# An attention block with graph mask: c's transfers ahead of the next keys, one load of x at the beginning, and interleaved stack rows

## What was changed

The c rows of a batch's first group are sent ahead of the next batch's first keys instead of behind them. The second half of x of batch 2 is loaded at the beginning, into tiles of o that are free until then, and no longer in step 0. The three parts of the split operands are written to rows n, n+3, n+6, ... instead of to three blocks of 32 rows; queries and keys alike, so that the products meet as before. The second half of the layer-norm add moves from slot 9 to slot 10, and GpSimd's addition of beta waits for the c column of the same batch.

```diff
         def x_tiles(b, h):
-            return o[:, 2:4, :] if b == 0 and h == 1 else x_raw[:, :, :]
+            return o[:, 2 - b:4 - b, :] if b in (0, 2) and h == 1 else x_raw[:, :, :]
         def x_ready(b, h):
-            return (x_late, 16) if b == 0 and h == 1 else (x_loaded, 16 * h + 16 if b == 0 else upto(32, b, 16 * h))
+            if b in (0, 2) and h == 1:
+                return x_late, 16 + 8 * b
+            return x_loaded, 16 * h + 16 if b == 0 else upto(32, b, 16 * h) - (16 if b > 2 else 0)
...
+            sp.wait_ge(x_late, 16)
+            sp.dma_start(o[:, 0:2, :], x_v[2][:, 2:4, :]).then_inc(x_late, 16)
             sp.wait_ge(ones_made, 1)
...
-                if live(b):
+                if live(b) and (b, h) != (2, 1):
                     free, biased = ahead(sp, upto(T, b, 2 * h)), ahead(sp, upto(2, b, h))
...
-                        sp.dma_start(stack[n * HD:(n + 1) * HD, g * J:(g + 1) * J, :].bitcast(f32),
+                        sp.dma_start(stack[n:KS:3, g * J:(g + 1) * J, :].bitcast(f32),
                                      part[:, which, :].bitcast(f32)).then_inc(done, 16)
...
                 load_stack(minus(i, -1), 0, 0)
+                load_c(i, 0)
                 load_stack(minus(i, -1), 0, 1)
-                load_c(i, 0)
                 load_x(minus(i, -3), 0)
...
-                    act.dma_start((q_stack, k_stack)[which][parity(b)][2 * HD:3 * HD, g * J:(g + 1) * J, :].bitcast(f32),
+                    act.dma_start((q_stack, k_stack)[which][parity(b)][2:KS:3, g * J:(g + 1) * J, :].bitcast(f32),
...
-                    if s in ((5, 7) if i == B else (8, 9)):
-                        ln2_add(back, s // 6 if i == B else s - 8)
+                    if s in ((5, 7) if i == B else (8, 10)):
+                        ln2_add(back, s // 6 if i == B else s // 2 - 4)
...
                     wait(pool, ln2_step, upto(LN2_STEPS, minus(b, 2), 16 + 4 * h))
+                    pool.wait_ge(c_step, upto(3 * G, b, 3))
```

## The computation

```python
# x: 16 batches of 512 nodes x 256, adj: 512 x 512
norm_adj = adj * deg_inv_sqrt[:, None] * deg_inv_sqrt[None, :]
gcn = norm_adj @ (x @ w_gcn) + b_gcn
x = layernorm(x + gcn)
q, k, v = split(x @ w_qkv)                       # 8 heads of 32
attn = softmax(where(adj == 0, -inf, q @ k.T * 32 ** -0.5))
o = (attn @ v) @ w_proj + b_proj
att = o + layernorm(o) * ln_gamma + ln_beta
out = layernorm(x + att)
```

## Baseline

| what | before |
|---|---|
| median of three runs | 948.19 us (948.03 to 949.5) |
| profiled execution, its own time | 947.77 us |
| span of the profile | 946.0 us |
| TensorE matmuls busy | 866.4 us, 92% |
| VectorE busy | 777.4 us, 82% |
| ScalarE busy | 756.1 us, 80% |
| GpSimd busy | 133.4 us, 14% |
| q_stack<-c_rows, issue to landing | 2.7 us median, 64 issues |
| k_stack<-stage_hi, issue to landing | 7.5 us median, 64 issues |
| x_raw<-in_x, issue to landing | 3.6 us median, 31 issues |

### Profiler output for the unedited kernel

The page is one execution under the profiler, slowest core; times in us unless marked ns, Lnnn a source line. Parts: engine busy times, 40 slices in busy tenths (PEclk is TensorE's granted clock), DMA queues, the critical chain, the costliest instruction groups (busy, mean ns, idle before and its releaser), DMA issues. The chain is left out here.

```text
span 946.0 us, 15588 instructions
## 1 busy us (share of the span) xinstructions
PE 866.4 (92%) x4684; PEld 556.8 (59%) x4684; DVE 777.4 (82%) x2384; ACT 756.1 (80%) x1875; POOL 133.4 (14%) x114
## 2 busy tenths in 40 slices
PE   5766999999999999999999999999999999979893
PEld 4654656666575666656575666657565665646341
DVE  6675777888889898888989888888989889786865
ACT  4155898888888888888889898888888888888971
POOL 4101010111112021111102011111102111111111
PEclk9987999999999999999999999999999999999997
DMA  5458445273656536274555627265653627355001
GB/s 158 60 72 115 68 67 80 45 104 58 79 90 85 95 52 102 40 105 76 79 91 76 102 43 107 46 90 91 79 91 59 103 43 89 58 69 90 2 24 45
DMA packets 49187, 71.59 MB, mean 76 GB/s; under 512 B 5328, under 2 KB 23760, under 8 KB 49104
## 3 DMA queue, kind: packets, MB, share of 16 engines
q1 hardware_dynamic: 48816, 70.08, 48.2%
q10 hardware_dynamic: 288, 0.52, 0.5%
HBM read 11.27 MB, written 8.39 MB: 21 GB/s over the span
## 5 line engine op out<-in xcount | busy, mean ns | idle before, releaser
L603 ACT ACTIVATE neg_s<-neg_s,neg_max 128x512 f32<-128x512 f32 x512 | 369.8, 724 | 84.2 <-DVE neg_max L801 82.4
L801 DVE CUSTOM_DVE_ANT_0 neg_s<-ps,negmask 128x512 f32<-128x512 f32 x512 | 332.7, 685 | 59.0 <-issue 32.7
L595 ACT ACTIVATE pt<-ps 128x512 f32<-128x512 f32 x512 | 275.1, 593 | 18.0 <-PE ps L482 17.8
L482 PE MATMUL ps<-q_stack,k_stack 98*128 98x512 f32 x512 | 269.1, 583 | 8.6 <-DMA q_stack<-c_rows 8.4
L478 PE MATMUL ps<-negmask_t,ident_b 128*128 128x512 bf16 x512 | 200.2, 391 | 9.0 <-ACT pt L595 9.0
L458 PE MATMUL ps<-k_stack,q_stack 96*128 96x512 f32 x512 | 177.2, 416 | 24.8 <-DVE c_rows L791 10.7
L458 PEld LDWEIGHTS ps<-k_stack,q_stack 96*128 96x128 f32 x512 | 98.6, 193 | 65.5 <-DVE neg_max L801 20.4
L495 PE MATMUL ps<-pt,v 128*32 128x512 f32 x1024 | 124.0, 602 | 0.0
L478 PEld LDWEIGHTS ps<-negmask_t,ident_b 128*128 128x128 bf16 x512 | 49.5, 97 | 125.6 <-issue 72.1
L482 PEld LDWEIGHTS ps<-q_stack,k_stack 98*128 98x128 f32 x512 | 102.9, 201 | 12.6 <-issue 11.9
L603 ACT ACTIVATION_READ_ACCUMULATOR neg_s<-neg_s,neg_max 128x1 f32 x512 | 101.2, 198 | 0.0
(11 more groups left out here) (102 smaller groups left out, 1416.1 us busy)
## 6 DMA issues: line engine op xcount, KB each, us to landing
k_stack<-stage_hi SPq DMA_DIRECT2D x64, 256.0 KB, 7.5
q_stack<-stage_hi SPq DMA_DIRECT2D x63, 256.0 KB, 5.3
q_stack<-stage_lo SPq DMA_DIRECT2D x32, 256.0 KB, 5.6
x_raw<-in_x SPq DMA_DIRECT2D x31, 256.0 KB, 3.6
k_stack<-stage_lo SPq DMA_DIRECT2D x31, 256.0 KB, 9.7
out<-o SPq DMA_DIRECT2D x15, 512.0 KB, 6.0
pt<-in_adj SPq DMA_DIRECT2D x2, 512.0 KB, 4.3
q_stack<-c_rows SPq DMA_DIRECT2D x64, 8.0 KB, 2.7
```

What stands on the lines that cost most here:

```text
L482: nc.tensor.matmul(ps[:, bank, :], k_stack[parity(b)][0:KC, h, m * P:(m + 1) * P], q_stack[parity(b)][0:KC, h, :], start=False, stop=True) ...
L595: nc.scalar.activation(pt[:, (b * UNITS + u) % PT_RING, n, :], ps[:, st_bank(u, n)[0], :], ACT.Exp).then_inc(p_exp, 1)
L603: nc.scalar.activation(neg_s[:, (b * TILES + k) % MS_RING, :], neg_s[:, (b * TILES + k) % MS_RING, :], ACT.Exp, bias=neg_max[:, parity(b), ...
L801: nc.vector.tensor_tensor_reduce(out=neg_s[:, (b * TILES + k) % MS_RING, :], in0=ps[:, SA + (k if k < 4 else k + 1 if k < 20 else k + 2) % ...
```

## Expected

TensorE, busy 92% of the span, was taken as the bound outside the fill. Nine tenths of 10.7, three quarters of 8.4 and 1 make about 17 us gained, 2 us return: 933 us, range 926 to 942 us.

## Measured

Run time went down by 3.3%.

The changed kernel takes 918.24 us (median of six runs, 917.55 to 920.04) against 948.85 us for the kernel before on the same chips: a ratio of 0.9671, with a 95% interval of 0.9651 to 0.9692. It is 3.3% faster.

What follows compares the result with a forecast made beforehand.

Steps and rivals of the forecast that it cites:

- The start, of which about 1 us was counted: Fill: interleaved rows and early x of batch 2 touch the 4.1 us wait for first keys; about 1 us gained.
- c's longest wait, 3.9 us, at three quarters of its length: TensorE's 7 waits for c's transfer, 8.4 us in all, longest 3.9 us; three quarters of the 8.4 counted as gain.
- The copy of c, 0.78 us late in each batch: TensorE's 14 waits, 10.7 us, for VectorE's copy of transposed c; with the add behind it, nine tenths go.
- c lands in time ahead of the keys, and the keys have time: Copy some 1.5 us earlier, no three 256 KB key transfers ahead: c lands before needed; keys wanted only next step.
- About 2 us come back as waits for the row maxima: Loss set against the gains: 2 us return as waits for the row maxima.
- GpSimd's addition holds up VectorE's subtraction: Subtraction ending c's column, 1.14 us, overlaps GpSimd's beta addition; starting that later gives VectorE about 1 us, off the path.
- The strongest way to the other side, slower transfers from interleaved rows: Stack transfers half again as long, first key wait doubles, second c late: about 953 us; slower by over 0.2%: chance 0.04.

## Afterwards

### Why the prediction was right in direction and too small

The forecast was 933 us, at least 926; the kernel takes 918.2. **The main cause of the gain is that the transfers that TensorE waits for, the first keys themselves and what is queued behind the stacks of keys and queries, land sooner.** Writing the stacked parts to every third row does that, and it alone took the kernel from 949.6 to 928.5 us, 21 of the 31 us. For c's transfer, sending c ahead of the keys does it too; together with the moved layer-norm add that gave 924.1 us. Moving the add, with GpSimd's wait, gave nothing alone (949.6 us); on top of the rows it gave another 10 us (918.2 us).

*The start, of which about 1 us was counted: the step that failed.* The prediction gave the interleaved rows and the early x together about 1 us, of the 4.1 us wait for the first keys, without a reason for so little, and c's longest wait, 3.9 us, at three quarters of its length: some 4 us for the fill. The stretch up to batch 2 gave 15.5 us, and the rows alone gave 15.7 us there: 6.4 us of the 15.5 lie up to the first transpose of c, 6.8 between the first and the second, 2.3 behind that.

Two things were missed. First, the waits in the fill cost more than they last, since TensorE's clock falls behind them. In the kernel before, the wait for the first keys and the stretch behind it; then the window from the first transpose of c to the second, cut at the wait for c (start and end, length, the busy time with the number of instructions of TensorE, of its weight loads, of VectorE, ScalarE and GpSimd, the granted clock, the share of the transfer engines, GB/s):

```profile
48.50:52.70 4.20, 0.07 (x2) 0.06 (x1) 1.53 (x4) 0.00 (x0) 0.00 (x0) 0.79 1.01 134
52.70:57.80 5.10, 5.10 (x20) 4.72 (x21) 3.32 (x14) 2.15 (x6) 1.28 (x1) 0.50 0.00 0
...
84.60:93.10 8.50, 4.56 (x19) 3.02 (x17) 3.53 (x12) 4.97 (x14) 0.00 (x0) 0.93 1.03 128
93.10:98.80 5.70, 5.64 (x13) 3.66 (x13) 1.91 (x5) 2.55 (x6) 0.00 (x0) 0.51 0.00 0
98.80:114.60 15.80, 15.80 (x100) 11.61 (x100) 12.57 (x40) 13.72 (x36) 1.29 (x1) 1.00 0.70 99
```

and, from its timeline, matmuls there:

```profile
87.46 0.39 PE L359 MATMUL ps<-at_hi,x_hi 128*128 128x512 f32 x1
87.70 0.40 PE L359 MATMUL ps<-at_hi,x_lo 128*128 128x512 f32 x1
...
93.16 0.77 PE L482 MATMUL ps<-q_stack,k_stack 98*128 98x512 f32 x1 [3.91 <-DMA q_stack<-c_rows]
...
96.31 0.63 PE L327 MATMUL ps<-yt_lo,wq_hi 128*128 128x512 f32 x1
96.73 0.63 PE L327 MATMUL ps<-yt_hi,wq_hi 128*128 128x512 f32 x1
```

While TensorE stands 3.91 us, the transfer engines are busy all the time (1.03); for the 5.7 us behind the wait the granted clock is 0.51, the lower level of 1.2 GHz, and neighbouring matmuls of 512 columns start 0.42 us apart instead of 0.24. By these spacings some 2.4 of the 5.7 us are lost, so the wait costs about 3.9 + 2.4 = 6.3 us (an estimate). In the same way the 4.1 us wait for the first keys is followed by 5.1 us at 0.50; with the rows alone changed, that wait is gone and the granted clock is 1.00 all the way from 40 to 60 us. After the change the same two transposes of c are 23.2 us apart instead of 30.0:

```profile
78.20:101.40 23.20, 23.14 (x131) 16.68 (x130) 17.99 (x55) 20.77 (x54) 2.68 (x3) 1.00 0.49 115
```

Second, a late load of x in the fill was not looked for. The kernel before shows it, and what TensorE waits for behind it:

```profile
72.78 1.45 DVE L720 TENSOR_SCALAR x_hi<-x_raw,d_inv 128x256 fp32r<-128x256 f32 x1 [2.48 <-DMA x_raw<-in_x]
...
76.30 1.40 PE L458 MATMUL ps<-k_stack,q_stack 96*128 96x512 f32 x2 [3.46 <-DVE neg_max L801]
```

VectorE stands 2.5 us for the load, and TensorE then 3.5 us for the next row maximum. Loading that half of x early, alone, was worth 3.4 us (946.0 us for the kernel); it is worth nothing measurable beside the interleaved rows, which bring that load in time too.

*The copy of c, 0.78 us late in each batch: right sum, wrong reason.* The prediction said that putting the layer-norm add behind the copy removes nine tenths of 10.7 us. Where the add is moved and c's transfer is also freed from the queue, it does: the loop gave 1.17 us a batch (12.9 us in 11 batches, where the two waits came to 11.0). But the wait was worth nothing by itself. With the add moved alone, the copy came 1.6 us sooner after its transpose, and TensorE's waits for c's transfer rose from 8.4 to 21.8 us. The copy and the queue were two steps of one chain, on which TensorE waits further down; adding their waits as if each could be taken away by itself was luck, and it held because the change shortened both.

*c lands in time ahead of the keys, and the keys have time: right.* After the change no wait for c's transfer is left, and none for keys.

*About 2 us come back as waits for the row maxima: at another place, and somewhat more.* The waits for the row maxima fell; it is the exponentials on ScalarE for which TensorE waits 12.6 us instead of 9.0, 3.6 us more.

*GpSimd's addition holds up VectorE's subtraction: right.* The 32 subtractions fell from 19.1 to 5.6 us. That was worth no time by itself: the kernel with only the moved add and this wait was no faster. The two were not run apart, so what the wait adds beside the rows stays open.

*The strongest way to the other side, slower transfers from interleaved rows: the opposite happened.* The keys' high part landed after 3.6 us instead of 7.5.

Between profiled runs the fill's first stretch varies: up to the first transpose of c it took 84.6 us before, and 81.5 and 85.9 us in two kernels (c's place with the moved add, and the moved add alone) that differ from it hardly at all up to there: the first matmul on the keys, at 52.7 us before, came at 51.8 and 54.2. The three kernels with interleaved rows got there after 75.8 to 78.2 us, ahead of all others. Differences of 2 to 3 us between fills are therefore not explained here, the 2.3 us between the whole change and the kernel with only the rows and the moved add among them.

### What to carry to other kernels

In this kernel a short transfer that an engine waits for was only as quick as the queue ahead of it (two of 8 KB landed after 1.8 us in the median, and after 5.9 us behind three of 256 KB with the add moved alone). So before moving its producer, look at what was issued in front of it and whether the transfer engines are busy at that time; an earlier producer alone may only turn one wait into another. When two waits lie on one chain, test their causes together and apart before adding them up. And weigh waits of several microseconds in the fill above their length, by the granted clock of the stretch behind them.

### What the runs showed of the hardware

Transfers of 256 KB into 32 neighbouring rows landed after 7.5 us (keys' high part, median; 5.6 us where they were issued behind c), and into every third row of 96 after 3.6 to 3.9 us, at the same number of packets and bytes; the share of the transfer engines' time fell from 48.2% to 30.8% by the rows alone. The Trainium skill, page "SBUF — State Buffer", section "Door 1: The DMA port swizzle (why `[64,N]` ≈ `[32,N]`)", says that the partition number picks one of 16 ports and that a block of 32 rows reaches only 8 of them. By that rule rows spread over 96 partitions reach all 16, and the traces agree in direction; how much the rule would give was not worked out, and no run here tells the ports from another effect of the spacing.

A subtraction of 128 x 16 elements on VectorE took 1.14 us beside GpSimd's addition and 0.17 us without it. The same page, section "Who interferes with whom", says that a VectorE instruction with two inputs in SBUF contends with a GpSimd instruction that reads SBUF, and that the ports they share are locked for one of them at a time; the trace agrees, for the addition ran from 406.53 us for 1.29 us and the subtraction, started at 406.71, ended at 407.85.

After a wait of 3.9 us TensorE ran 5.7 us at a granted clock of 0.51, and neighbouring matmuls of 512 columns started 0.42 us apart in place of 0.24. After a wait of 4.1 us it ran 5.1 us at 0.50.
